# Order of decays, scans and spreading copies in the state-space stage of a hybrid block

### Which function is being tuned?

```python
zxbcdt = u @ in_proj_w.T                 # z, xBC (x, B, C), dt
dt = softplus(dt_raw + dt_bias);  A = -exp(A_log)
xBC = silu(conv4(xBC))                   # causal, 4 taps
# per chunk of 32 tokens, 32 heads of width 8, 128 states
Y_diag = einsum('bclhn,bcshn,bhcls,bcshp->bclhp', C, B, exp(segsum(A*dt)), x*dt)
states = einsum('bclhn,bhcl,bclhp->bchpn', B, decay_states, x*dt)
states = scan over chunks of (exp(sum of A*dt) * state + states)
Y_off  = einsum('bclhn,bchpn,bhcl->bclhp', C, states, exp(A_cs))
y = layernorm(Y_diag + Y_off) * ln_w * silu(z)
x = x + y @ out_proj_w.T
```

### What does the change do?

On VectorE, `mix` 6 and 7 go ahead of all the scans, `out_add` of the previous sequence goes between the second and third scan part, and `shift_vector` between the third and the fourth. On ScalarE, the spreading copies are cut into two halves of four; exponent 0 goes ahead of the first half and exponent 1 ahead of the second, with the exponent for the next sequence's dt between them. No operation is added or removed.

```diff
 # VectorE, batch(b, par, left)
                 mix(b, 5)
+                mix(b, 6)
+                mix(b, 7)
                 scan(b, 0)
                 scan(b, 1)
-                mix(b, 6)
+                if has_before(b):
+                    out_add(b - 1)
                 scan(b, 2)
-                mix(b, 7)
-                scan(b, 3)
                 if left > 1:
                     shift_vector(dve, b + 2)
-                if has_before(b):
-                    out_add(b - 1)
+                scan(b, 3)
                 y_join(b)
 # ScalarE
-            def spread_x(b):
-                act.wait_ge(s["xdt_done"], b + 1)
-                if has_before(b):
-                    act.wait_ge(s["yd_mm"], b * SG)
-                for c in range(CT // 2):
-                    for j in range(CT):
-                        last = act.activation(x_diag[...c...], x_dt[...c...], ACT.Copy)
-                last.then_inc(s["xd_act"], 1)
+            def spread_x(b, c):
+                if c == 0:
+                    act.wait_ge(s["xdt_done"], b + 1)
+                    if has_before(b):
+                        act.wait_ge(s["yd_mm"], b * SG)
+                for j in range(CT):
+                    last = act.activation(x_diag[...c...], x_dt[...c...], ACT.Copy)
+                if c == CT // 2 - 1:
+                    last.then_inc(s["xd_act"], 1)
...
                 copies(b)
-                spread_x(b)
-                if left:
-                    exp_dt(b + 1)
                 for g in range(SG):
                     exp_diff(b, g)
+                    if g < CT // 2:
+                        spread_x(b, g)
+                    if g == 0 and left:
+                        exp_dt(b + 1)
                     if 2 <= g < 2 + QT:
                         fill_out(b, 2 * g - 4)
                         fill_out(b, 2 * g - 3)
```

More of the change, by code:

```diff
@@ L1974, in copies @@
                                ACT.Copy).then_inc(s["b_done"], 1)
-            def spread_x(b):
-                act.wait_ge(s["xdt_done"], b + 1)
-                if has_before(b):
-                    act.wait_ge(s["yd_mm"], b * SG)
-                for c in range(CT // 2):
-                    for j in range(CT):
[L1982 to L1985, removed]
-                last.then_inc(s["xd_act"], 1)
+            def spread_x(b, c):
[4 more added lines that the diff above has]
+                for j in range(CT):
+                    last = act.activation(
+                        x_diag[j * CH:(j + 1) * CH, :, c, :, j * HP:(j + 1) * HP],
+                        x_dt[c * CH:(c + 1) * CH, :, :].rearrange("p t (g j x) -> p t g j x", g=SG, j=CT)[:, :, :, j, :],
+                        ACT.Copy)
+                if c == CT // 2 - 1:
+                    last.then_inc(s["xd_act"], 1)
             def exp_diff(b, g):
```

### What does the profiler show before the change?

The page is one execution under the profiler, slowest core; times in us unless marked ns, Lnnn a source line. Parts: engine busy times, 40 slices in busy tenths (PEclk is TensorE's granted clock), DMA queues, the critical chain, the costliest instruction groups (busy, mean ns, idle before and its releaser), DMA issues.

```text
span 2774.2 us, 62048 instructions
## 1 busy us (share of the span) xinstructions
PE 2428.7 (88%) x21968; PEld 1784.7 (64%) x21968; DVE 1959.3 (71%) x5809; ACT 1469.9 (53%) x2778; POOL 1296.4 (47%) x1816
## 2 busy tenths in 40 slices
PE   4999999999999969979974999999999977988991
PEld 3666555665556548868863666666667656886881
DVE  3887888878888748856656566676666657885666
ACT  1555555555555546645552556565555646654550
POOL 0444455445544437766652324242333305774661
PEclk9999999999999986769996899999989987768996
DMA  7443444334443301113332000000000000112336
GB/s 161 63 59 49 59 59 59 56 51 59 59 59 53 42 29 47 47 56 89 91 100 83 2 2 2 2 2 2 2 2 2 2 2 29 48 51 78 91 89 192
DMA packets 118421, 140.68 MB, mean 51 GB/s; under 512 B 21452, under 2 KB 79953, under 8 KB 118000
## 3 DMA queue, kind: packets, MB, share of 16 engines
q1 hardware_dynamic: 101232, 102.68, 19.9%
q0 software_dynamic: 16896, 34.12, 3.6%
HBM read 45.85 MB, written 40.54 MB: 31 GB/s over the span
## 4 chain that ended last, share of the span: by engine, by line
PE 52%; DVE 19%; issue 10%; POOL 9%; ACT 7%; DMA 2%; SPq 1%; DVEq 0%; POOLq 0%; ACTq 0%
DVE state L1846 4%; POOL probs_t L562 3%; PE psum L1655 3%; POOL acc L568 3%; PE psum L476 3%; PE psum L1219 3%; DVE x_sb L1393 3%; PE psum L543 2%; PE psum L582 2%; PE psum L1193 2%; PE psum L1194 2%; PE psum L1703 2%; PE psum L1195 2%; PE psum L653 2%; DVE psum L485 2%
## 5 line engine op out<-in xcount | busy, mean ns | idle before, releaser
L485 DVE CUSTOM_DVE_ANT_0 psum<-psum,causal 128x512 f32<-128x512 f32 (+3 forms) x1024 | 481.7, 512 | 148.6 <-PE psum L476 145.5
L553 ACT ACTIVATE probs_t<-psum 128x512 f32<-128x512 f32 (+1 forms) x768 | 388.8, 523 | 356.8 <-PE psum L543 355.8
L562 POOL TENSOR_SCALAR_AFFINE_SELECT probs_t<-probs_t 128x256 f32<-128x256 f32 x512 | 189.8, 407 | 455.8 <-ACT probs_t L553 455.8
L1328 POOL DMA_INDIRECT y_tok<-yb,xb x272 | 265.8, 977 | 161.8 <-issue 128.0
L476 PE MATMUL psum<-ls,qs 96*128 96x512 f32 (+3 forms) x1024 | 323.8, 359 | 10.0 <-DVE mx_raw L485 6.3
L543 PE MATMUL psum<-qs,ls 98*128 98x512 f32 (+3 forms) x1024 | 311.9, 348 | 4.4 <-ACT probs_t L553 2.4
L476 PEld LDWEIGHTS psum<-ls,qs 96*128 96x128 f32 x1024 | 182.5, 194 | 185.3 <-DVE mx_raw L485 88.4
L996 POOL DMA_INDIRECT x_slot<-pay,pos_i x256 | 254.2, 993 | 93.3 <-issue 74.3
L2071 POOL TENSOR_SCALAR dt_r<-dt_v 128x128 f32<-128x128 f32 x16 | 9.2, 576 | 438.5 <-DVE dt_v L1767 438.5
L543 PEld LDWEIGHTS psum<-qs,ls 98*128 98x128 f32 x1024 | 177.7, 192 | 42.4 <-ACT probs_t L553 29.1
L1292 DVE TENSOR_TENSOR bh<-psum,bs 128x512 f32<-128x512 f32 x136 | 94.1, 692 | 139.2 <-ACT bs L1254 135.2
(11 more groups left out here) (336 smaller groups left out, 6805.5 us busy)
## 6 DMA issues: line engine op xcount, KB each, us to landing
qs<-q_h SPq DMA_DIRECT2D x96, 256.0 KB, 5.4
xb<-x_slot SPq DMA_DIRECT2D x272, 66.0 KB
y<-y_tok SPq DMA_DIRECT2D x32, 512.0 KB, 3.5
qs<-q_l SPq DMA_DIRECT2D x48, 256.0 KB, 5.6
qs<-r_h SPq DMA_DIRECT2D x32, 256.0 KB, 6.2
y_tok<-yb,xb POOLq DMA_INDIRECT x272
x_sb<-in_x SPq DMA_DIRECT2D x16, 256.0 KB, 5.4
qs<-r_l SPq DMA_DIRECT2D x16, 256.0 KB, 5.7
```

The source lines that it names most:

```text
L485: last = dve.tensor_tensor_reduce(out=bank[n % 3][:, at:at + w_q], in0=bank[n % 3][:, at:at + w_q], in1=causal[:, L - w_q:L], scale=1.0, s ...
L553: act.activation(probs_t[:, i % 2, h % HG, UNIT_AT[k]:UNIT_AT[k] + UNIT_COLS[k]], bank[3 + m % 2][:, 0:UNIT_COLS[k]], ACT.Exp).then_inc(s[ ...
L562: last = pool.affine_select(out=p[:, :, at:at + P], in_=p[:, :, at:at + P], compare_op=ALU.is_ge, fill=0.0, base=0, pattern=[[0, 2], [1, P ...
L1328: pool.indirect_dma_start(out=y_tok[f][:, :], out_offset=bass.IndirectOffsetOnAxis(ap=xb[:, j2, k, D:D + 1].bitcast(I32), axis=0), in_=yb[ ...
```

### What were the times without the change?

| what | value |
|---|---|
| time, median of 3 runs | 2785.82 us (2782.82 to 2787.51) |
| the profiled execution's own time | 2776.01 us |
| its span in the profile | 2774.2 us |
| busy in the span: TensorE / VectorE / ScalarE / GpSimd | 88% / 71% / 53% / 47% |
| state-space stage, first and last `from_state` | 1558.5 and 2278.8 us |
| two starts of `y_join`, successive sequences at full clock | 1803.95 and 1849.65 us |
| VectorE, `out_add` of one sequence (L1856, four operations) | 1.11 us |
| ScalarE, its eight spreading copies of one sequence (L1982) | 3.38 us |
| VectorE, its eight spreading copies (L1808) | 4.33 us |

### What happened to the run time?

Change in run time: -0.47%.

The changed kernel takes 2770.31 us (median of 20 runs, 2760.42 to 2781.94); the kernel before, measured beside it, 2785.03 us (20 runs, 2769.4 to 2792.38). The ratio is 0.9953, with an interval of 0.9938 to 0.9968: 0.47% faster, about 14.7 us. The profiled executions took 2776.01 us before, near the low end of its runs, and 2769.02 us after. So one pair of traces shows only half of the difference.

A forecast was written before the change was run, and what follows sets the result against it. It took TensorE's waits, for mix 0 and then SiLU of z, to set each 46 us sequence, with the clock unknown; 0.6 us in each of 15 repetitions gave +9 us, and it forecast 2796 us, between 2766 and 2826.

The forecast's parts named there:

- the early idle time moves and does not go: State-space stage, early in each sequence: TensorE's 2.08 us wait moves to the first product with the decays, about as long.
- a second idle time opens: Ahead of the state's product, which must wait for SiLU of z: a second gap of about 2 us.
- a full-clock sequence gets longer: Sequence's end: SiLU of z ends near 1845.9, so the state's product, started at 1845.29 before, comes 0.6 us later.
- an early gain of 0.3 to 0.4 us: First product with the decays: TensorE, at 1819.01 before, wins only this, since mix 0 ends near 1818.7.
- the sum of +9 us: State-space stage: 0.6 us later in each of 15 repetitions, +9 us.
- the change in the clock's cost: Half-speed clock behind the early gap in about every second repetition, about 4 us lost each; called the unknown.
- the moved gap no longer lets the clock fall: Strongest way to the faster side: eight clock drops at 4.4 us vanish, about 2760 us; chance of faster 0.25.
- Eight falls at 4.4 us: State-space stage: the clock drops that would vanish if the moved gap no longer let the clock fall.
- The half-clock stretch read as some 12 us: Behind the early gap, in about every second repetition: clock at half speed for some 12 us.
- busy without a break ahead of mix 0: VectorE, from the sequence's start: said to work without a break, reaching mix 0 only at 1817.92.

### Why was the prediction wrong?

**The main cause.** The change makes the kernel faster because TensorE's clock costs the state-space stage less than before. At full clock its order is worth nothing that the runs can show. Measured from VectorE's first scaled x to the last `y_join`, the stage takes 764.4 and 775.7 us in two traces of the kernel before (mean 770.0), and 760.6 and 754.0 us in two traces of the changed one (mean 757.3): 12.7 us less, of the 14.7 us that the medians differ by. With TensorE's idle times filled by extra matmuls, so that the clock stays up in all but the first and last sequences, it takes 727.5 us before and 729.6 after, and the kernels cannot be told apart (2741.87 and 2740.65 us). So the fall of the clock costs about 42.5 us before and 27.7 us after. That difference of 14.8 us, less the 2.1 us by which the filled stage got longer, is the gain in the stage.

**Right: the early idle time moves and does not go.** The prediction said that TensorE would wait for VectorE's mix 0 instead of ScalarE's exponent 0, about as long. It waited 2.08 us before and 1.97 us after.

**Right in kind: a second idle time opens, and a full-clock sequence gets longer.** Forecast were about 2 us ahead of the state's product (`from_state`) and 0.6 us per sequence; 1.99 us and 0.4 to 0.5 us were measured (46.15 us against 45.70). But the prediction's own times for that wait, from 1844.9 us, where the product would stand after an early gain of 0.3 to 0.4 us, to 1845.9, where SiLU of z would end, give only 1.0 us. What it did not name is that the products with decays 6 and 7 waited for their mixes in the kernel before:

```profile
1834.87 0.46 PE L1668 MATMUL psum<-x_diag,decay 128*32 128x32 f32 x32 [1.02 <-DVE decay L1838]
...
1837.70 0.46 PE L1668 MATMUL psum<-x_diag,decay 128*32 128x32 f32 x32 [0.39 <-DVE decay L1838]
```

With those mixes ahead of the scans both waits are gone, TensorE comes to the state's product earlier, and it stands idle there instead.

**Wrong: the sum of +9 us.** The sum charged 0.6 us to each of 15 sequences and took nothing for the first. With the gaps filled the 15 steps cost 6.1 us more (682.0 to 688.1 us), not 9. And the first sequence is unlike the rest: there is no output of an earlier sequence to project, and the products with decays 6 and 7 wait 1.64 and 2.37 us behind the scans. Its windows with the gaps filled, before and after:

```profile
1515.58:1561.05 45.47, 41.45 (x596) 29.84 (x596) 23.92 (x42) 24.70 (x44) 14.72 (x24) 0.92 0.01 2
1511.09:1552.58 41.49, 40.16 (x604) 29.06 (x604) 24.01 (x42) 25.01 (x44) 14.28 (x24) 1.00 0.01 2
```

It is 4.0 us shorter, once: 2.7 us less idle time of TensorE (4.0 to 1.3), and 1.3 us less busy time, although eight matmuls more run in it. The clock stood at half for about 7 us there before, behind the first of those waits, and not at all after, so not all of the 4.0 us is a gain at full clock.

**Wrong, and the step that turned the sign: the clock.** The prediction put the change in the clock's cost at nothing in its sum: it took the falls to go on as before, with a second idle time as one more risk, and had "the moved gap no longer lets the clock fall" as the way to the other side. Neither happened. The falls went on, in about every second sequence as before, but most cost less: 3.0 us (49.11 less 46.15) against 4.4 in one trace of the kernel before (50.08 less 45.70) and 7.3 in half of the falls of the other (53.13 less 45.80). Two things are behind this. The stretch of half clock behind the moved early gap is shorter, 6.8 us in 11 of the 13 falls of the steady sequences, where the kernel before has mostly 10 to 17 us in one piece. And in nearly all of these sequences another stretch of 3.4 us follows the second gap and lies almost whole on the state's product, which takes as long at a mean clock of 0.63 (4.30 us) as at 1.00 (4.40 us). So a second idle time that looked like a second danger cost no clock time that the rows show.

The whole stage bears this out. The clock stood at half nearly as long in both kernels, 102 and 130 us in the two traces before, 113 and 102 after. But 27 and 29 us of that lie on the state's product after, and none before. Elsewhere half-clock time fell from a mean of 116 us to 80. At the 0.43 us that each us cost in the kernel before (4.4 of 10.2, 7.3 of 17.1), those 36 us are worth some 16 us by estimate, near the 14.8 us found with the gaps filled.

The Trainium skill, "TensorE: Matmul & The Clock Gate", section "Terms", puts the penalty of throttled time at about that time multiplied by one less the share of clock pulses let through, so at half of it where the clock is halved. The trace agrees for the kernel before, roughly: 4.4 us for 10, 7.3 for 17. It doesn't for the changed kernel, 3.0 us for 10, as part of it falls where TensorE's clock doesn't set the pace; the measurement decides.

**The size of the clock's cost was taken from one trace.** Eight falls at 4.4 us gave 35 us. The profiled execution, at 2776 us, was 9 us below the median of its kernel. With its early gap filled the kernel before takes 2741.87 us, where it took 2786.63 beside it, so the whole cost is nearer 45 us.

**Smaller slips.** The terms add up to 2794.8 us, not 2796. The half-clock stretch read as some 12 us is 10 us (19 us at a mean clock of 0.73). VectorE was not busy without a break ahead of mix 0: it stood idle for 0.93 us, up to 1809.94. None of these turns the sign. And that the time lies inside the stated range was luck: the way to the faster side that the prediction named is not the one that the kernel took.

**What the parts do alone.** ScalarE's part alone has the best full-clock sequence, 45.4 us, and makes the kernel 0.65% slower; VectorE's part alone makes it 0.71% slower. In both the clock falls in nearly every sequence once it has begun (51.2 and 51.1 us each), where the kernel before and the whole change alternate. With ScalarE's part alone the early gap moves just as in the whole change, yet 10 to 14 us at half clock follow it in one piece, so the move alone does not shorten the stretch. With VectorE's part alone 3.4 us at half clock lie on the state's product as in the whole change, but some 10 us follow the early gap, sequence after sequence. So neither part carries the gain, and the parts don't add.

**What stays open.** That the falls in the steady sequences come with the idle times is shown, since filling the gaps takes the falls away. Two controls are missing: as many extra matmuls at another place, and the changed kernel with only one of its two gaps filled. Why the clock falls in every second sequence in one order and in every one in another, and why the stretch behind the moved gap is shorter in the whole change, is not settled: the early idle times of the changed kernel are 1.1 to 2.2 us long, a fall came behind one of 1.4 us and none behind one of 2.2, and no run moved one of them alone by small steps.

### What carries over to other kernels?

Before costing a change of order in a loop that TensorE nearly fills, read the granted clock of each repetition: where it is below 1.00 behind a short idle time, the fall may be worth more than the reorder, and a few matmuls in the gap, whose result is written over later, show how much (here nine per sequence, 1.6% of the kernel). Look also at what the half-clock time lies on: here 10 us of it cost 4.4 us in one order and 3.0 in the other. A gain or loss of some 0.5% in such a loop can come from how often the clock falls and on which instructions, so test a change of order with the gaps filled as well, and take more than one trace. And cost the first repetition of a pipelined loop by itself, since the work that hides a wait later isn't there yet.

### What was not expected of the hardware?

An idle time of TensorE of 2.0 us, once in 46 us of otherwise nearly full work, was followed by 7 to 17 us at half clock in about every second sequence of the kernel before, and with the gap filled by none in the steady sequences. The falls keep in step with the loop: with ScalarE's part alone nine sequences in a row took 51.1 to 51.3 us, although an undisturbed one takes 45.4. There a sequence shorter by 0.3 us at full clock went with a change from every second sequence to every one; whether the length is what matters was not tested.
